# Intermediate tensors stored by row blocks against by blocks of 16 columns, in an attention layer followed by two scans

### Which function is being tuned?

```python
def s6_scan(x, A, Bv, Cv, Dv, res_scale):
    """x: [N, L, C]. h_t = h_{t-1} @ A + Bv * x_t; y_t = Cv*h_t + (Dv + res)*x_t."""
    ...

# x is [2, 256, 256, 192], float32
x = x + mdta(group_norm(x), ...)   # 1x1 conv to q,k,v, 3x3 depthwise, channel attention, 1x1 conv
n = group_norm(x)
y_h = s6_scan over rows (H) of n for each column
y_v = s6_scan over columns (W) of n for each row
diag, anti = s6_scan along the two diagonals, added at the diagonal pixels only
x = x + y_h + y_v + diag_map + anti_map
```

### What does the change do?

`x1_d`, `part_d` and `out` change from [3, 128, (H + 1) W] to [16, 3, 128, 16 H + 256]: one block for each 16 columns. Within a block, a partition's 4096 numbers are contiguous, ordered by chunk of 8 rows, then column, then row in the chunk. The second scan then moves one run of 16 KB for each partition and tile where it moved 32 runs of 512 B; the store of the V stage and the loads and stores of the first scan move 16 runs of 512 B where they moved one of 8 KB, and each of them is issued as three transfers, one for each j. The on-chip buffers, the arithmetic, the waits' places and the bytes moved stay as they are.

```diff
--- before.py
+++ after.py
@@ -633,6 +633,16 @@
 
 
 LO = C - 128
+COLS = 16
+
+
+def row_block(d, hb):
+
+    return d.rearrange("n j p e -> p j n e")[:, :, :, hb * COLS * R:(hb + 1) * COLS * R]
+
+
+def by_columns(t):
+    return t[:, :, :].rearrange("p j (n e) -> p j n e", e=COLS * R)
 
 
 def wide_products(nc, dst, weights, x, n):
@@ -694,7 +704,6 @@
             @block.sync
             def _(sp):
                 src = xc.rearrange("j p n -> p j n")
-                dst = x1_d.rearrange("j p n -> p j n")
                 sp.dma_start(x_row0[:, :, :], src[:, :, 0:W]).then_inc(s_row0, 16)
 
                 def load_half(c, h):
@@ -718,10 +727,11 @@
                         if c > 0:
                             sp.wait_ge(s_cp, 12 * (c - 1) + 6 * (h + 1))
                             if h == 1:
-                                sp.dma_start(dst[:, :, (c - 1) * NPX:c * NPX], xb[:, :, :]).then_inc(s_store, 16)
+                                for j in range(3):
+                                    sp.dma_start(row_block(x1_d, c - 1)[:, j], by_columns(xb)[:, j]).then_inc(s_store, 16)
                             if c < NCH:
                                 load_residual(c, h)
-                sp.wait_ge(s_store, 16 * NCH)
+                sp.wait_ge(s_store, 48 * NCH)
 
             @block.gpsimd
             def _(pool):
@@ -838,7 +848,7 @@
                     if j == 0:
                         act.wait_ge(s_x1, 4 * c + 2 * (h + 1))
                         if h == 0 and c > 0:
-                            act.wait_ge(s_store, 16 * c)
+                            act.wait_ge(s_store, 48 * c)
                     done = 12 * c + 6 * h + 2 * j
                     if done:
                         act.wait_ge(s_cp, done)
@@ -1000,17 +1010,16 @@
         with nc.Block() as block:
             @block.sync
             def _(sp):
-                src = x1_d.rearrange("j p n -> p j n")
-                dst = part_d.rearrange("j p n -> p j n")
-
                 def load(n):
-                    sp.dma_start(xb[n % RING][:, :, :], src[:, :, n * R * W:(n + 1) * R * W]).then_inc(s_load[n % RING], 16)
+                    for j in range(3):
+                        sp.dma_start(by_columns(xb[n % RING])[:, j], row_block(x1_d, n)[:, j]).then_inc(s_load[n % RING], 16)
                 for n in range(RING):
                     load(n)
                 for n in range(NB):
                     sp.wait_ge(s_z, 12 * (n + 1))
-                    sp.dma_start(dst[:, :, n * R * W:(n + 1) * R * W], xb[n % RING][:, :, :]).then_inc(s_store[n % RING], 16)
-                    sp.wait_ge(s_store[n % RING], 16 * (n // RING + 1))
+                    for j in range(3):
+                        sp.dma_start(row_block(part_d, n)[:, j], by_columns(xb[n % RING])[:, j]).then_inc(s_store[n % RING], 16)
+                    sp.wait_ge(s_store[n % RING], 48 * (n // RING + 1))
                     if n + RING < NB:
                         load(n + RING)
 
@@ -1043,7 +1052,7 @@
             def _(act):
                 def make_u(n, a):
                     if a == 0:
-                        act.wait_ge(s_load[n % RING], 16 * (n // RING + 1))
+                        act.wait_ge(s_load[n % RING], 48 * (n // RING + 1))
                     if n > 0:
                         act.wait_ge(s_h_wide, R * (n - 1) + HALF * (a + 1))
                         act.wait_ge(s_h_shared, R * (n - 1) + HALF * (a + 1))
@@ -1077,7 +1086,7 @@
                         nc.gpsimd.tensor_copy(u[a][:, :, :, W + d], flat[:, :, lo:lo + (HALF - 1) * step + 1:step]).then_inc(s_ucol, 1)
 
                 def e_diagonals(n):
-                    pool.wait_ge(s_load[n % RING], 16 * (n // RING + 1))
+                    pool.wait_ge(s_load[n % RING], 48 * (n // RING + 1))
                     if n >= 2:
                         pool.wait_ge(s_efix, 2 * (n - 1))
                     for d in range(2):
@@ -1150,7 +1159,6 @@
 
 
 def w_scan_phase(nc, sb, pb, sem, *, H, W, x1_d, part_d, out, amat, v_scan, co):
-    COLS = 16
     HALF = COLS // 2
     NB = W // COLS
     HB = H // R
@@ -1170,7 +1178,10 @@
         shared_ps = pb(ctx, "w_shared_ps", [128, PSUM_BANK])
 
         def columns(d, j, n):
-            return d[j][:, 0:H * W].rearrange("p (b e) -> p b e", b=HB)[:, :, n * COLS * R:(n + 1) * COLS * R]
+            return d[n, j][:, 0:COLS * H]
+
+        def flat(t, j):
+            return t[:, j, :, :].rearrange("p b e -> p (b e)")
 
         def split(v, pattern):
             return v.rearrange(pattern, r=R)
@@ -1180,11 +1191,11 @@
             def _(sp):
                 def load_x(n):
                     for j in range(3):
-                        sp.dma_start(xw[n % 2][:, j, :, :], columns(x1_d, j, n)).then_inc(s_load[n % 2], 16)
+                        sp.dma_start(flat(xw[n % 2], j), columns(x1_d, j, n)).then_inc(s_load[n % 2], 16)
 
                 def load_part(n):
                     for j in range(3):
-                        sp.dma_start(pw[n % 2][:, j, :, :], columns(part_d, j, n)).then_inc(s_part[n % 2], 16)
+                        sp.dma_start(flat(pw[n % 2], j), columns(part_d, j, n)).then_inc(s_part[n % 2], 16)
                 for n in range(2):
                     load_x(n)
                     load_part(n)
@@ -1195,7 +1206,7 @@
                         load_x(n + 2)
                     sp.wait_ge(s_z, 3 * COLS * (n + 1))
                     for j in range(3):
-                        sp.dma_start(columns(out, j, n), pw[n % 2][:, j, :, :]).then_inc(s_store[n % 2], 16)
+                        sp.dma_start(columns(out, j, n), flat(pw[n % 2], j)).then_inc(s_store[n % 2], 16)
                     if n + 2 < NB:
                         sp.wait_ge(s_store[n % 2], 48 * (n // 2 + 1))
                         load_part(n + 2)
@@ -1291,7 +1302,7 @@
 
 
 def relayout(out, H, W):
-    o = out[:, :, :H * W].reshape(3, 128, H // R, W, R).transpose(0, 2, 4, 3, 1).reshape(3, H, W, 128)
+    o = out[:, :, :, :COLS * H].reshape(W // COLS, 3, 128, H // R, COLS, R).transpose(1, 3, 5, 0, 4, 2).reshape(3, H, W, 128)
     return np.stack([np.concatenate([o[b], o[2, :, :, LO * b:LO * b + LO]], axis=-1) for b in range(B)])
 
 
@@ -1339,10 +1350,10 @@
     inputs = {k: np.ascontiguousarray(v) for k, v in inputs.items()}
     nc = bacc.Bacc("TRN2", target_bir_lowering=False, num_devices=1)
     aps = {k: nc.dram_tensor(k, list(v.shape), F32, kind="ExternalInput").ap() for k, v in inputs.items()}
-    pitch = (H + 1) * W
-    x1_d = nc.dram_tensor("x1_d", [3, 128, pitch], F32, kind="Internal").ap()
-    part_d = nc.dram_tensor("part_d", [3, 128, pitch], F32, kind="Internal").ap()
-    out = nc.dram_tensor("out", [3, 128, pitch], F32, kind="ExternalOutput").ap()
+    blocks = [W // COLS, 3, 128, COLS * H + 256]
+    x1_d = nc.dram_tensor("x1_d", blocks, F32, kind="Internal").ap()
+    part_d = nc.dram_tensor("part_d", blocks, F32, kind="Internal").ap()
+    out = nc.dram_tensor("out", blocks, F32, kind="ExternalOutput").ap()
     build(nc, **aps, x1_d=x1_d, part_d=part_d, out=out, H=H, W=W)
     r = run_bass_kernel_spmd(nc, [inputs], core_ids=[0])
     return relayout(r.results[0]["out"], H, W)
```

### What did one profiled run look like?

How to read it: one execution, slowest core, us unless ns; L and a number is a source line. 1 busy time by engine, 2 the same in 40 slices (tenths; PEclk the granted TensorE clock), 3 DMA queues, 4 the chain that set the end, 5 groups by cost and what they waited for, 6 DMA issues and landing times. The chain is left out here.

```text
span 7446.6 us, 73939 instructions
## 1 busy us (share of the span) xinstructions
PE 6467.5 (87%) x26770; PEld 3293.0 (44%) x26770; DVE 6398.9 (86%) x5008; ACT 3734.4 (50%) x4785; POOL 125.9 (2%) x414
## 2 busy tenths in 40 slices
PE   0059999999989999999799999999969999577776
PEld 0025555555545555555444444444424444233333
DVE  6769999999969999999889999999958888455555
ACT  0025655556546555555546666656557777111111
POOL 0000000000000000000000000000001111000000
PEclk9999999999989999999899999999989999788888
DMA  9941111111011111111034444444435665999998
GB/s 244 243 100 34 34 26 34 34 34 34 9 44 34 25 34 34 34 34 27 7 146 186 170 173 169 174 179 170 178 152 237 262 258 226 276 284 286 288 281 243
DMA packets 711810, 1012.15 MB, mean 136 GB/s; under 512 B 9728, under 2 KB 600544, under 8 KB 650176
## 3 DMA queue, kind: packets, MB, share of 16 engines
q1 hardware_dynamic: 711616, 1009.50, 44.7%
HBM read 707.48 MB, written 301.99 MB: 136 GB/s over the span
## 5 line engine op out<-in xcount | busy, mean ns | idle before, releaser
L538 DVE SCALAR_TENSOR_TENSOR acc<-y,v,acc 128x2048 f32<-128x2048 f32 x1344 | 3050.6, 2340 | 138.9 <-ACT acc L466 71.0
L915 DVE SCALAR_TENSOR_TENSOR acc<-y,v,acc 128x2048 f32<-128x2048 f32 x672 | 1537.2, 2397 | 30.4 <-ACT acc L827 30.4
L349 PE MATMUL y_ps<-x_in,wfold 96*128 96x512 f32 x3072 | 1459.0, 600 | 11.2 <-issue 7.1
L396 PE MATMUL tap_ps<-y,diag 128*128 128x512 f32 x2560 | 1112.0, 593 | 0.4
L447 ACT ACTIVATE y<-y_ps,bias_y 128x512 f32<-128x512 f32 x768 | 527.4, 687 | 605.0 <-PE y_ps L349 605.0
L396 PEld LDWEIGHTS tap_ps<-y,diag 128*128 128x128 f32 x2560 | 479.1, 189 | 587.8 <-issue 584.1
L349 PEld LDWEIGHTS y_ps<-x_in,wfold 96*128 96x128 f32 x3072 | 534.1, 191 | 434.6 <-issue 428.8
L466 ACT ACTIVATE acc<-tap_ps,v 128x512 f32<-128x512 f32 x512 | 351.7, 687 | 704.0 <-PE tap_ps L396 704.0
L1241 ACT ACTIVATE w_x<-w_x,u_add,u_mul 128x2048 f32<-128x2048 f32 x96 | 192.3, 2082 | 831.8 <-DMA w_x<-x_d 831.8
L363 PEld LDWEIGHTS t_ps<-sel,acc 128*128 128x128 f32 x3072 | 387.6, 142 | 454.9 <-issue 353.3
L1251 DVE SCALAR_TENSOR_TENSOR w_p<-w_h,v_scan,w_p 128x256 f32<-128x256 f32 x768 | 344.9, 477 | 265.3 <-DMA w_p<-part_d 265.3
(11 more groups left out here) (179 smaller groups left out, 7017.2 us busy)
## 6 DMA issues: line engine op xcount, KB each, us to landing
x_in<-x_cm SPq DMA_DIRECT2D x64, 1536.0 KB, 9.0
x_half<-xc SPq DMA_DIRECT2D x64, 1536.0 KB, 8.3
res<-xc SPq DMA_DIRECT2D x64, 1536.0 KB, 13.4
x_d<-xb SPq DMA_DIRECT2D x32, 3072.0 KB, 9.9
h_x<-x_d SPq DMA_DIRECT2D x32, 3072.0 KB, 10.2
part_d<-h_x SPq DMA_DIRECT2D x32, 3072.0 KB, 8.9
w_x<-x_d SPq DMA_DIRECT2D x48, 2048.0 KB, 18.0
w_p<-part_d SPq DMA_DIRECT2D x48, 2048.0 KB, 17.6
```

The costliest lines, as they stand in the source:

```text
L349: ins = nc.tensor.matmul(dst[:, 0:n], wfold[:, k, 128 * j:128 * j + 128], xt[:, k, u * 512:u * 512 + n], start=(k == 0), stop=(k == 1))
L396: ins = nc.tensor.matmul(tap_ps[u % 2][:, :], diag[:, pe_taps.index((j, (dy, dx))), :], yview(y[s][j], dy, dx, q * UR, UR), start=(n == 0) ...
L538: nc.vector.scalar_tensor_tensor(a, yview(y[s][j], dy, dx, 0, R), v128[:, j, tap:tap + 1], a, ALU.mult, ALU.add).then_inc(s_dw, 1)
L915: nc.vector.scalar_tensor_tensor(a, y[s][j][:, dy:dy + R, dx:dx + W], v128[:, 3 if j < 2 else 4, tap:tap + 1], a, ALU.mult, ALU.add).then_ ...
```

### How fast was the old version?

| | us |
|---|---|
| median of 3 runs (lowest to highest) | 7438.66 (7428.72 to 7442.05) |
| the profiled execution's own time | 7448.44 |
| its span | 7446.6 |
| PE, DVE, ACT busy in the span | 6467.5 (87%), 6398.9 (86%), 3734.4 (50%) |
| DRAM read, written | 707.48 MB, 301.99 MB |

### What was predicted before the run?

The prediction took the second scan to be bound by its transfers in 512 B runs. From 7438.7 us it took 257 for the loop and 17 for first loads and last stores, added 20 for the producers: about 7185 us, range 7130 to 7290.

### Did it help?

The edit saved 3.5% of the run time.

| | before | changed |
|---|---|---|
| median us | 7433.69 (4 runs, 7426.72 to 7442.05) | 7185.34 (4 runs, 7178.75 to 7187.95) |
| ratio, 95% interval | | 0.9653 (0.9636 to 0.9669) |
| span of the profiled execution | 7446.6 | 7182.4 |

A forecast was written before the change was run, and what follows sets the result against it.

The forecast's parts named there:

- Main cause: Second scan: bound by its transfers, DMA share 1.08 at 284 GB/s, VectorE waiting about 18 us after nearly every block.
- The rate: Second scan with long runs: full engines pass about 397 GB/s, so 18.9 MB per block fall from 66 to about 47.5 us.
- The floor: Second scan: one step takes 2.90 us where nothing is waited for, so 16 steps take at least 46.4 us.
- The loop: Second scan's loop: from 1033 us to about 16 x 48.5 = 776 us, 257 us less.
- First loads and last stores: Second scan's first loads and last stores, bare before the change: another 15 to 20 us gained, 17 in the sum.
- The producers: V stage and first scan, now with 512 B runs: a loss of 5 us and 15 us, 20 together.
- The sum: Whole kernel: 7438.7 - 257 - 17 + 20, about 7185 us.
- The strongest way to be slower: First scan: 512 B pieces 6.7 MB apart at say 190 GB/s, about 1060 us, whole about 7455; chance of slower 0.05.

### Why was the prediction right, and the term that it mis-sized?

**Main cause.** The prediction said that full DMA engines bound the second scan and that long runs would relieve them. That was so: in the second scan the 16 DMA engines were the limit, and each 512 B run cost them about 11 ns beside the time of its bytes. By the profile a 512 B packet took 31.2 ns (share 1.082 x 16 engines x 1000 us / 554,991 packets); after the change the packets, 14.6 KB on average, took 567 ns (0.919 x 16 x 700 / 18,168), 25.7 bytes per ns, at which 512 B would be 19.9 ns. The rates with the engines full say nearly the same: 512 B take an engine 28.8 ns at 284 GB/s and 19.1 ns at the 429 GB/s of a full stretch with long runs. The rate rose from 284 to 379 GB/s, VectorE's wait for the partial result fell from 265.3 to 36.6 us, and the loop of the second scan, from the start of its first step to that of its last, from 1032.8 to 787.3 us. With unused bytes put between the runs, so that only their length went back to 512 B while they stayed within one block and on the old 256 byte grid, the loop took 1027.7 us and the kernel, in its one run, 7441.4 us: all of the gain gone. With 2 KB runs the kernel took 7251.0 us. So it is the length of the runs and, but for the small effect of their start told below, not where they lie. Nor is it the engine that issues them: with ScalarE issuing the loads of the partial result in the kernel before, beside SyncE, the rate was 277 GB/s and the kernel 0.7% slower, and while both issued side by side an issue took 14.4 us instead of 7. In every variant it was the DRAM side that was cut into short runs, and the buffer on the chip was contiguous, so nothing here says what short runs on the chip's side would cost.

By the Trainium skill, DMA: Bandwidth & Descriptors, section Why small descriptors are slow, each packet on the engine's internal bus carries a fixed overhead of about 3 cycles on trn2. The trace agrees that there is a fixed part, with 11 ns at 512 B and 9 ns at 2 KB (88.6 - 2048 / 25.7), but not on its size: with the 32-byte beats of that section 3 cycles would add 3 to 16, about a fifth, to a 512 B packet, which is an estimate, and measured were 11 ns on 19.9, more than half. The measurement decides.

**The rate.** The prediction took 397 GB/s for long runs, from the first scan's 258 GB/s at a share of 0.65. Measured: 379 GB/s at a share of 0.92 over the second scan, and 429 and 430 GB/s in two stretches in which transfers of two kinds were under way together, first a reload of the partial result and an x load, then the x load and a store:

```profile
6765.00:6785.00 20.00, 16.87 (x70) 8.14 (x68) 10.81 (x25) 0.00 (x0) 0.00 (x0) 0.83 1.01 429
...
6818.00:6835.00 17.00, 16.03 (x78) 7.97 (x76) 12.36 (x28) 0.00 (x0) 0.00 (x0) 1.00 1.01 430
```

So full engines passed more than the 397 assumed, and at 429 GB/s the 18.9 MB of a block need 44 us, less than the 46.4 us of its 16 steps. A block came to 787.3 / 16 = 49.2 us where 48.5 was forecast ("about 49" a line earlier), but not because the transfers took 47.5 us of it: that the number came so near is partly chance.

**The floor.** The prediction gave 2.90 us for a step of the second scan and so a floor of 46.4 us for a block of 16. That held, and it is what a block now mostly takes: 256 steps of 2.90 us are 742 us, the 36.6 us of waits that are left make 779, and the loop took 787. The waits that are left end on the reload, which starts only when the store of the same buffer has landed: one store took 36.0 us, sharing the engines with an x load, and its reload 17.7 us. That the order of the transfers and no longer their sum causes these waits is a reading of the rows (the share is 0.92); no variant changed the order.

**The loop.** Forecast -257 us, measured -245.5. Of these 228.7 are the wait for the partial result (265.3 - 36.6). Beside the waits and 256 steps of 2.90 us the loop held 25 us before and 8 us after, and most of these 17 us can be read in the TensorE clock, which was in no term of the forecast. In a wait of 18 us the granted clock stood at 0.58 of full speed, the lower of its two levels (1.2 of 2.4 GHz) for most of it, and it stayed low for the next step. The kernel before, windows across one wait, and in the chain the first step after it and one at full clock:

```profile
6961.00:6979.00 18.00, 0.00 (x0) 0.00 (x0) 0.21 (x1) 0.00 (x0) 0.00 (x0) 0.58 1.17 290
6979.00:6985.00 6.00, 5.34 (x18) 2.72 (x18) 3.69 (x9) 0.00 (x0) 0.00 (x0) 0.57 1.11 278
...
6986.00:6995.00 9.00, 9.00 (x46) 4.53 (x46) 7.17 (x17) 0.00 (x0) 0.00 (x0) 1.00 1.18 293
```

```profile
6979.66 1.22 PE w_wide_ps L1223 x4
6980.89 1.15 PE w_shared_ps L1226 x2
6982.04 1.05 PE w_shared_ps L1230 x4
6983.09 1.64 PE w_wide_ps L1217 x4
...
6986.57 1.06 PE w_wide_ps L1217 x4
6987.63 0.63 PE w_wide_ps L1223 x4
6988.26 0.63 PE w_shared_ps L1226 x2
6988.89 0.58 PE w_shared_ps L1230 x4
```

The first four pieces take 5.06 us where the same four take 2.90 at full clock. The waits after the change were shorter (5.7 us at the longest against 19.9), and so was the time at the low clock: over most of the second scan the granted clock rose from 0.87 to 0.98. That this is where the 17 us went is a reading of the rows; no variant changed the clock alone.

**First loads and last stores.** Forecast -17 us, measured -3.1 at the start and -7.3 at the end, -10.4 together. At the start the loads gained 6.7 us (30.9 us from the first issue to the first step before, 24.2 changed), but they were issued 3.6 us later after the first scan's last step (29.6 us against 26.0), behind the first scan's last store, now in 512 B runs.

**The producers.** The V stage and the first scan, which write for the next stage, now move 512 B runs. Forecast +20 us, of it 15 in the first scan and 5 in the V stage; measured +6.9. This was the term that was sized most wrongly. The first scan's steps took 775.8 us before and 775.9 after, although its DMA share rose from 0.65 to 0.95. One block of it takes 775.8 / 32 = 24.2 us, not the 23.3 that the prediction counted with, so 6.3 MB per block ask for 259 GB/s where 512 B runs gave 284. The room can be read at SyncE. While the first scan's steps ran it waited 497.7 us for VectorE to finish a block before the change and 208.8 us after it; its other waits, 250.4 and 182.8 us, were for its own store. Before and changed:

```profile
SPq L1012 <- DVE h_x L1128: 473.7, 29, 63.8
SPq L1007 <- DMA part_d<-h_x: 250.4, 28, 10.4
...
SPq L1021 <- DVE h_x L1137: 192.1, 29, 29.5
SPq L1015 <- DMA part_d<-h_x: 182.8, 28, 7.7
```

Nobody in the steady part of the first scan waited for a load. The loss was 6.8 us at the hand-over from the V stage, where the last store must land and the first loads arrive before anything can run; with x1_d alone put back by rows it was gone (28.5 us against 35.6, and 28.8 before).

**The sum.** -245.5 - 10.4 + 6.9 = -249.0 us against the forecast -254, from medians 248.4. That 7185.3 us fell on the forecast 7185 is partly chance: the gain was put 11.5 us too high in the loop and 6.6 us too high at start and end, the loss 13.1 us too high in the producers, and the median of before had come down by 5 us with its fourth run.

**The strongest way to be slower,** that 512 B pieces 6.7 MB apart would run well below 284 GB/s, at 190, did not come: the first scan moved 259 GB/s of such pieces at a share of 0.96 in its steady 600 us, 30.3 ns a packet (0.961 x 16 x 600 / 304,394), no more than the 31.2 ns of those that stood 8 KB apart.

### What carries over to other kernels?

When short runs are unavoidable between two stages that want different orders, give the long runs to the stage that waits for transfers with full DMA engines and the short ones to the stages with idle DMA engines: here the same number of 512 B packets cost 245 us in one stage and 7 us in the other two. The room of the stage that takes them is its bytes per block over its time per block, to be set against the rate that short runs reached in a stretch with full engines. Transfers that the chain of waits doesn't name count as well, if they use the engines at the same time.

### What did the runs show of the hardware that had not been expected?

The start of a short run counts. 512 B runs with 64 bytes between them took 33.2 ns, with 256 bytes between them 31.5 ns, and with them the first scan's share went from 1.04 to 0.96 at the same 255 GB/s; the loop differed by 31 us (1059.1 and 1027.7). Each of the two variants ran once, and they do not tell whether 256 bytes is the grid that counts or a smaller one.

By the Trainium skill, DMA: Bandwidth & Descriptors, section How a descriptor splits into AXI transactions, a descriptor that does not start on a 256 byte boundary begins with a transaction from the boundary below, whose unused bytes cost beats too. With 64 bytes between them three runs in four start off that grid; the trace agrees, with the 1.7 ns more on average.

An engine that issues transfers of many short runs while the DMA engines are full is held: ScalarE, given the first six loads of the partial result, each of 4096 runs, spent 71.6 us in issuing them and did its first multiplication only then, and the second scan's first step came 47 us later than with SyncE issuing alone. With 128 runs of 16 KB in each, SyncE issued three transfers in 1.3 us where one of 4096 runs had taken it 6 to 7 us.
